# Weight loads issued from GpSimd's queue, and an attention loop with its matmuls in step order

**Profile.** One profiled execution on the slowest core, in us unless ns is written; L12 is line 12 of the kernel. 1 busy time (PEld: TensorE's weight loads), 2 busy tenths in 40 slices (PEclk: granted clock), 3 DMA queues, 4 the chain that ended last, 5 costly groups with the idle time before them and its releaser, 6 DMA issues.

```text
span 8623.6 us, 52973 instructions; the slowest of 8 cores (8438.3 to 8623.6 us)
## 1 busy us (share of the span) xinstructions
PE 5130.4 (59%) x15200; PEld 1544.8 (18%) x15497; DVE 1478.3 (17%) x1664; ACT 1249.9 (14%) x1668; POOL 1251.5 (15%) x524
## 2 busy tenths in 40 slices
PE   5425454354455455464465555566666488898888
PEld 0011101010011011011011111111112133333333
DVE  1231212111111111111114222111112211001110
ACT  0110001001211212212211111133330000000000
POOL 2100000001322322322210000033322000000000
PEclk8665555555667566676686677787888689888878
DMA  8763324333134143152164567701006233332233
GB/s 256 209 207 104 93 67 152 120 100 96 51 98 133 51 117 113 51 151 79 51 168 118 136 170 196 195 21 29 20 11 181 69 58 59 88 103 54 54 73 112
DMA packets 1082130, 909.37 MB, mean 105 GB/s; under 512 B 730581, under 2 KB 859861, under 8 KB 1081839
## 3 DMA queue, kind: packets, MB, share of 16 engines
q1 hardware_dynamic: 945728, 681.14, 30.7%
q10 hardware_dynamic: 136120, 224.83, 7.4%
HBM read 676.81 MB, written 224.77 MB: 105 GB/s over the span
## 4 chain that ended last, share of the span: by engine, by line
PE 42%; DMA 22%; POOL 10%; DVE 9%; ACT 8%; issue 5%; SPq 1%; ACTq 1%; another core or an unknown queue 1%; DVEq 0%; POOLq 0%
POOL p2prb L807 7%; PE p5g L1522 6%; PE p5u L1488 6%; PE p5g L1482 5%; DMA p1wqt<-wbf_wq 5%; ACT p2prb L803 4%; PE p1q L715 3%; PE p2s L812 3%; DMA xmid_d<-p2xmf 3%; PE p2av L817 3%; DMA wbf_down_all<-p0wb 2%; DVE p2rrow L824 2%; POOL p4prb L1212 2%; PE p4av L1187 1%; PE p4ow L1269 1%
## 5 line engine op out<-in xcount | busy, mean ns | idle before, releaser
L1488 PE MATMUL p5u<-p5rms,p5wu 128*128 128x512 bf16 x2048 | 870.2, 425 | 66.1 <-DVE p5silu L1496 59.0
L1482 PE MATMUL p5g<-p5rms,p5wg 128*128 128x512 bf16 x1965 | 834.0, 424 | 62.8 <-ACT p5silu L1494 62.8
L807 POOL TENSOR_TENSOR p2prb<-p2prb,c_mwin 128x4608 bf16<-128x4608 bf16 x64 | 567.8, 8872 | 1341.6 <-ACT p2prb L803 1341.6
L715 PE MATMUL p1q<-p1ln,p1wqt 128*128 128x512 bf16 x1003 | 485.0, 610 | 321.4 <-DMA p1wqt<-wbf_wq 314.7
L812 PE MATMUL p2s<-p2prb,c_ones 128*1 128x512 bf16 x576 | 283.9, 493 | 643.5 <-POOL p2prb L807 636.6
L1522 PE MATMUL p5g<-p5hp,p5wd 128*128 128x512 bf16 x2007 | 515.1, 422 | 61.5 <-DVE p5oat L1528 50.6
L824 DVE RECIPROCAL p2rrow<-p2srow 1x512 f32<-1x512 f32 x64 | 213.8, 3341 | 1547.8 <-ACT p2srow L822 1547.8
L503 ACT CAST p0wb<-p0wf 128x1024 bf16<-128x1024 f32 (+2 forms) x270 | 268.0, 993 | 1354.0 <-DVE p2xmf L860 338.5
L797 PE MATMUL p2sc<-p2qsp,p2ksp 128*128 128x512 bf16 x557 | 318.4, 592 | 147.7 <-ACT p2prb L803 95.6
L803 ACT ACTIVATE p2prb<-p2sc 128x512 bf16<-128x512 f32 x576 | 343.9, 597 | 364.0 <-PE p2sc L797 234.3
L1212 POOL TENSOR_TENSOR p4prb<-p4prb,c_tri 128x1024 bf16<-128x1024 bf16 x128 | 269.4, 2117 | 629.2 <-ACT p4prb L1206 555.0
(11 more groups left out here) (216 smaller groups left out, 4613.5 us busy)
## 6 DMA issues: line engine op xcount, KB each, us to landing
p0wf<-gate_all SPq DMA_DIRECT2D x128, 512.0 KB
p0wf<-up_all SPq DMA_DIRECT2D x128, 512.0 KB
p0wf<-down_all SPq DMA_DIRECT2D x128, 512.0 KB
p1wqt<-wbf_wq SPq DMA_DIRECT2D x512, 64.0 KB
wbf_gate_all<-p0wb ACTq DMA_DIRECT2D x128, 256.0 KB
p2wo<-wbf_wo SPq DMA_DIRECT2D x64, 512.0 KB
wbf_up_all<-p0wb ACTq DMA_DIRECT2D x128, 256.0 KB
wbf_down_all<-p0wb ACTq DMA_DIRECT2D x128, 256.0 KB
```

Of the source, the lines that this page charges most:

```text
L715: e.matmul(ps_q[mi][:], wqt[wsl][:, 128 * mi:128 * mi + 128], ln0[lsl][:, lstr * c:lstr * c + 512], start=(c == 0), stop=(c == 15)),
L807: e.tensor_mul(prb[:], prb[:], sb["c_mwin"][:, 4608 * g:4608 * (g + 1)]),
L1482: Sd.op("pe", lambda e, c=c, qh=qh, wsl=wsl: e.matmul(ps_g[:, 512 * qh:512 * qh + 512], wg[wsl][:, 128 * c:128 * c + 128], rms2[:, 1024 * ...
L1488: Sd.op("pe", lambda e, c=c, qh=qh, wsl=wsl: e.matmul(ps_u[:, 512 * qh:512 * qh + 512], wu[wsl][:, 128 * c:128 * c + 128], rms2[:, 1024 * ...
```

**Starting point.**

| what | value |
|---|---|
| median of 3 runs | 8575.93 us (8471.05 to 8587.3) |
| the profiled execution | 8625.16 us |
| its span, core 6 | 8623.6 us |
| span of the other cores | 8438.3 to 8600.1 us |
| TensorE busy | 5130.4 us (59%) |
| VectorE, ScalarE, GpSimd busy | 1478.3, 1249.9, 1251.5 us |
| causal attention loop, 5590 to 6460 us: TensorE busy, granted clock | 551.9 us, 0.80 |
| same stretch: ScalarE, GpSimd busy, DMA share | 317.4 us, 269.4 us, 0.09 |
| windowed attention, 1800 to 4330 us: TensorE busy, granted clock | 1304.4 us, 0.65 |
| causal projections, 4330 to 5590 us: TensorE busy, granted clock, DMA share | 686.5 us, 0.70, 0.62 |

**Computes.**

```python
k = jnp.concatenate([k_p, k_r], axis=-1)
q = jnp.concatenate([q_p, q_r], axis=-1)
scores = jnp.einsum('bqhd,bkhd->bhqk', q, k) * scale
scores = jnp.where(causal[None, None], scores, jnp.finfo(scores.dtype).min)
probs = jax.nn.softmax(scores, axis=-1)
out = jnp.einsum('bhqk,bkhd->bqhd', probs, v).reshape(b, s, H)
```

**Change tried.** It does two things. The pump's loads are issued by GpSimd in place of SyncE (GpSimd gets DMA semaphores of its own). In the causal attention, the sums and value matmuls of step j stand after the scores, exp and mask of step j itself, where before those of step j-1 stood; and the buffer of probabilities alternates by head, where before it alternated by step.

```diff
-                   for e in ("sync", "act")}
+                   for e in ("sync", "act", "pool")}
...
-            Sd.op("sync", lambda e, sl=sl, sv=sv, rblk=rblk, c0_=c0_, cw=cw:
+            Sd.op("pool", lambda e, sl=sl, sv=sv, rblk=rblk, c0_=c0_, cw=cw:
                   e.dma_start(out=wfp[sl][:, 0:cw],
                               in_=sv[rblk][:, c0_:c0_ + cw]),
                   writes=[Bf(f"p0wf{sl}")], dma=True)
...
-                            def sums_av(jj, h=h, hh=hh):
-                                prb = prb2[jj % 2]
-                                prbB = Bf(f"p4prb{jj % 2}")
-                                (the four matmuls of step jj)
+                            prb = prb2[h % 2]
+                            prbB = Bf(f"p4prb{h % 2}")
                             for j in range(16):
                                 pp = j % 2
-                                prb = prb2[pp]
-                                prbB = Bf(f"p4prb{pp}")
                                 (scores, exp, mask for j < 8)
-                                if j >= 1:
-                                    sums_av(j - 1)
-                            sums_av(15)
+                                (the four matmuls of step j)
```

More of the change, by code:

```diff
@@ L1214, in phase34 @@
                                           reads=[Bf("c_tri")], writes=[prbB])
-                                if j >= 1:
-                                    sums_av(j - 1)
-                            sums_av(15)
+                                for qh in range(2):
+                                    Sd.op("pe", lambda e, j=j, qh=qh, prb=prb:
+                                          e.matmul(ps_s1h[qh][:],
+                                                   sb["c_ones128"][:],
+                                                   prb[:, 512 * qh:512 * qh + 512],
+                                                   start=(j == 0), stop=(j == 15)),
+                                          reads=[prbB, Bf("c_ones128")], writes=[Bf("p0m"), Bf("p0e")])
+                                    Sd.op("pe", lambda e, h=h, hh=hh, j=j, qh=qh, prb=prb:
+                                          e.matmul(ps_av[:, 512 * qh:512 * qh + 512],
+                                                   vh_sb[:, 1024 * j + 128 * (h - 8 * hh):
+                                                         1024 * j + 128 * (h - 8 * hh) + 128],
+                                                   prb[:, 512 * qh:512 * qh + 512],
+                                                   start=(j == 0), stop=(j == 15)),
+                                          reads=[Bf("p4v"), prbB], writes=[Bf("p4av")])
                             Sd.op("act", lambda e: e.copy(srow[:, 0:512], ps_s1h[0][:]),
```

**Estimate beforehand.** The prediction took the attention loop, made serial by the change, to decide the time: about 650 us lost there and net zero for the moved loads, 100 us either way, giving 9200 us, range 9000 to 9400.

**Outcome.** The edit cost 11.5% of the run time.

The kernel takes 9559.74 us after the change (median of 10 runs, 9471.13 to 9701.03) against 8625.9 us before (median of 10 runs). The ratio is 1.1154, with a 95% interval of 1.1068 to 1.124: slower by 11.5%. The profiled execution took 9596.44 us, the span of its slowest core 9594.9 us. The median core takes 9504 us there, against 8495 us in the profile of before. In part of the runs the cores of one die have a lower granted clock and the kernel takes some per cent longer; the medians given here are of all runs, the ratios and what is called "the runs compared" leave those runs out.

What follows compares the result with a forecast made beforehand.

Steps and rivals of the forecast that it cites:

- The main cause: Causal attention loop: nothing of a step overlaps the next after the change; loss 430 to 742 us, about 650 us expected.
- its parts: Attention loop, masked step: four matmuls 2.08 us, scores 0.95, exp 1.26, mask 2.13, together 6.42; unmasked step without mask 4.29.
- The guess that TensorE, idle for more than half of each step: Attention loop: TensorE idles over half of each step, so the loss is nearer 742 us than 430 us: about 650 us.
- the one on the loads: Weight loads moved from SyncE's queue to GpSimd's: cannot touch the attention loop; net zero, 100 us either way.
- the prediction's sum: Whole kernel: about 650 us lost in the attention loop, net zero for the moved loads, predicted time 9200 us.
- some casts will wait longer: Moved weight loads: each is tied to GpSimd work ahead of it in order; no size of its own given.
- The hope that less waiting for query weights might pay: Freed SyncE queue removes TensorE's 231.1 us of query-weight waits and as much elsewhere; loop loses 430: about 8540 us; faster 0.01.

**Why the prediction was wrong.**

**The main cause was called right.** The kernel became slower chiefly because the attention loop became serial: with the loop's change alone its time rose by a ratio of 1.0857 (1.0712 to 1.1001), and the loop went from 882 us to 1562 us on the median core. TensorE takes its matmuls in program order, and with the sums and value matmuls of step j ahead of the scores of step j+1, no exp or mask of the next step can start before they end. The prediction took 650 us for it; in the whole change it was 679 us (1561 against 882).

**So were its parts.** From the trace of the kernel before it put a masked step at 5.1 to 6.42 us and an unmasked one at 3.1 to 4.29 us, by how closely the matmuls follow each other. (Its own terms for the lower unmasked figure, 1.69 and 1.26 us, add up to 2.95 us, not 3.1.) In the head read after the change a masked step took 6.64 us, an unmasked one 4.39 or 3.11 us. Of the two, 3.11 us belongs to a stretch with a granted clock of 1.00 (2.4 GHz), 4.39 us to one with 0.51 (close to 1.2 GHz). The guess that TensorE, idle for more than half of each step, would mostly keep the wider spacing held: it was busy for 46% of the loop, and its mean granted clock there fell from 0.79 to 0.62.

**Order and buffer.** With the order of after but two buffers by step, the loop took 1563 us: the order alone is enough to make it serial. With the order of before but one buffer, it took 1399 us (one run): the lone buffer alone costs 517 us, most of the loss too. The prediction named both and did not say that either suffices.

**The step that failed** is the one on the loads: "I put the net at zero, 100 us either way." With only the loads moved to GpSimd's queue the work ahead of the loop ended at 5878 us, where it ended at 5564 us, and the loop was as fast as before. In the whole change the loss ahead of the loop is 316 us. With the two measured terms the prediction's sum is 8576 + 679 + 316 = 9571 us, near the 9559.74 us measured (from the 8625.9 us that the kernel before took in the larger set of runs it is 9621 us); without the 316 us it is 9255 us, inside the range, which ended at 9400 us.

**What stood in place of zero.** The prediction named the mechanism ("some casts will wait longer") and gave it no price. SyncE runs ahead with the loads: in a pair read from the kernel before it issued one 9.6 us ahead of its cast, which found the data there. On GpSimd a load waits its turn behind rotary adds and mask multiplies (8.87 us each in the windowed attention; in the kernel after one runs from 2422.55 us and the loads follow at 2431.37 us), and the cast that comes next in the program waits for the transfer (5.5 us median). Waits of the casts for their loads rose from 434 us to 2262 us, on VectorE and ScalarE, whose order also holds the work of the phase. With each load issued one tile earlier, still by GpSimd, the work ahead of the loop ended at 5644 us: 234 of the 314 us came back, the queue and the landing time (5.6 us median) being the same. Slower transfers are not seen: a cast that waited for its load started a median of 6.5 us after the load's issue, in the kernel before as after. The remaining 80 us, all in the statistics and the projections, are not explained; GpSimd's time to issue, its waits for a free buffer (1104.9 us with the earlier loads, 436.0 us without), or a load that meets the small query-weight transfers may be in them, and none was tried.

**No gain from a freed SyncE queue.** The hope that less waiting for query weights might pay was rightly set low: over the whole run TensorE's waits for them rose from 314.7 us to 368.3 us. The Trainium skill (DMA: Bandwidth & Descriptors, Issuing engines are not separate DMA queues) says that loads of all issuing engines run on the same 16 DMA engines, and that another issuer saves only the time to issue. The runs agree: the same 909.37 MB were moved, and no stretch ahead of the loop became faster.

**What to carry to other kernels.**

In a loop of matmul, elementwise work, and matmul again, place the second matmul of a step behind the first one of the next step, and give the tile between them two buffers: this loop took 882 us with both, and over 500 us more with either one missing. When loads move to another engine's queue, ask what that engine does in program order between the moment the buffer is free and the load; here that lost prefetch cost about 230 us, and issuing one tile earlier gave it back.

**What the runs showed of the hardware that was not expected.**

- A load of 512 KB keeps GpSimd busy for 0.53 to 0.59 us, where SyncE's queue took 0.33 us. After the cast that frees its buffer, SyncE's load started within 0.14 us (974.70 to 974.84 us in the kernel before), GpSimd's after 0.62 us (1071.73 to 1072.35 us in the kernel after).
- A stretch's mean granted clock is not that of its matmuls. In the masked steps of the kernel after it is 0.63 (6047 to 6087 us), yet the matmuls follow each other at 0.51 to 0.58 us, as where it is 0.51, and not at the 0.31 to 0.38 us seen at 1.00.
- The same code after the loop took 2004 to 2170 us on different cores and runs. In the kernel before, core 2 took 2005 us at a granted clock of 0.92 and core 6 2169 us at 0.83: more than the difference between some kernels.
- A load of 512 KB that a cast waited for was there 4 to 9 us after its issue on either queue (median 6.5 us for the casts of 128x1024 ahead of 1700 us, 45 on SyncE's queue and 109 on GpSimd's): what moved with the queue was the time of issue, not the transfer.
